# Second attention image by image, with keys and values of images 1 to 7 made inside it

### What is the reference?

```python
def _L1_attn_ref(x, w_qkv, w_proj, qn_w, kn_w):
    B, T, C = x.shape                  # 8, 1024, 128
    HD = 2
    H = C // HD                        # 64
    qkv = x @ w_qkv.T
    q, k, v = jnp.split(qkv, 3, axis=-1)
    heads = lambda t: t.reshape(B, T, H, HD).transpose(0, 2, 1, 3)
    q = _rmsnorm(heads(q), qn_w)
    k = _rmsnorm(heads(k), kn_w)
    v = heads(v)
    scale = np.float32(1.0 / np.sqrt(HD))
    att = jnp.einsum('bhtd,bhsd->bhts', q, k) * scale
    causal = jnp.tril(jnp.ones((T, T), bool))
    att = jnp.where(causal, att, jnp.float32(-1e+30))
    att = jax.nn.softmax(att, axis=-1)
    y = jnp.einsum('bhts,bhsd->bhtd', att, v)
    y = y.transpose(0, 2, 1, 3).reshape(B, T, C)
    return y @ w_proj.T
...
t = t + _L1_attn_ref(_ln_t(t), ...)
t = t + _L1_ffn_ref(_ln_t(t), ...)
```

### What does the change do?

The order of the second attention becomes image by image (a pair is 2 units of one image, `TURN` = 4 pairs an image). Before it, only image 0, the own queries and the own keys are made. Keys and values of image b + 1 are made inside the attention of image b, at fixed chunks of it (`AT_K`, `AT_VAR`, `AT_V`), and share a ring of three slots of two banks with the chunks of scores, which are now 1024 columns (one bank for each of two sets of heads). The exponentials' ring holds two pairs. For the images made inside, the split into bf16 parts and the squares are on VectorE. Queries are loaded by image.

```diff
-BANKS = [[(0, 0)], [(1, 0)], [(0, 1), (0, 7)], [(1, 1), (1, 7)], [(0, 2), (0, 6)], [(1, 2), (1, 6)],
-         [(0, 3), (0, 5)], [(1, 3), (1, 5)], [(0, 4), (1, 4)]]
-NBK = len(BANKS)
-BPC = 3
-NCH = NBK // BPC
...
+CHUNKS = [[(0, 0)], [(0, 1), (0, 7)], [(0, 2), (0, 6)], [(0, 3), (0, 5)], [(0, 4), (1, 4)],
+          [(1, 0)], [(1, 1), (1, 7)], [(1, 2), (1, 6)], [(1, 3), (1, 5)]]
+NCH = len(CHUNKS)
+CW = SETS * HALF
...
+TURN = PAIRS // B
+NF = PAIRS * NCH
...
+WEIGHTED = {0: (0,), 1: (1,), 2: (2,), 3: (3,), 4: (4,), 5: (5,), 6: (6, 7)}
...
+LEAD = 2
+AT_K, AT_VAR, AT_V = 0, 9, 18
...
+def preparing(f):
+
+    b, at = divmod(f + LEAD, NCH * TURN)
+    return (b + 1, at) if b + 1 < B else (None, None)
+
+
+def slots():
+
+    items = [("xc", LAST)]
+    for f in range(-LEAD, NF):
+        if f >= 0:
+            items.append(("chunk", f))
+        b, at = preparing(f)
+        kind = {AT_K: "k", AT_VAR: "var", AT_V: "v"}.get(at)
+        if kind:
+            items.append((kind, b))
+    return items + [("c0", 0), ("va0", 0)]
...
+        def slot(item):
+            return bank(2 * (slot_items.index(item) % 3), 2)
+
+        def slot_free(pe, item):
+
+            i = slot_items.index(item) - 3
+            if i < 0:
+                CD.after(pe, [("kn1", 0), ("n1", 0), ("val", 0)][i])
+                return
+            kind, n = slot_items[i]
+            if kind == "chunk":
+                pe.wait_ge(d_exp, n + 1)
...
             def exponential(f):
 
-                u, c = f // NCH, f % NCH
+                p, c = f // NCH, f % NCH
                 act.wait_ge(d_qk, f + 1)
...
-                act.activation(ring[:, u % 4, c * BPC * HALF:(c + 1) * BPC * HALF], bank(BPC * ((f + 1) % 2), BPC),
-                               ACT.Exp).then_inc(d_exp, 1)
...
+                act.activation(ring[:, p % 2, c * CW:(c + 1) * CW], slot(("chunk", f)), ACT.Exp).then_inc(d_exp, 1)
...
+            for f in range(-LEAD, NF):
+                b, at = preparing(f)
+                if at == AT_VAR + 2:
+                    deviation(b)
+                if at == AT_VAR + 3:
+                    inverse_deviation(b)
+                if at == AT_VAR + 4:
+                    root(ss, "", b)
+                if at == AT_VAR + 5:
+                    inverse_root(ss, "", b)
+                if f >= 0:
+                    exponential(f)
...
+            for f in range(-LEAD, NF + NCH):
+                if 0 <= f < NF:
                     scores1(f)
...
+                if at == AT_K:
+                    slot_free(pe, ("k", b))
+                    CA.after(pe, ("xc", b))
+                    keys1(slot(("k", b)), b, 0)
+                if at == AT_K + 1:
+                    CP.done(keys1(slot(("k", b)), b, 1), ("k", b))
+                if at == AT_VAR:
+                    slot_free(pe, ("var", b))
+                    CD.after(pe, ("sq", b))
+                    CP.done(by_head(half(slot(("var", b)), 0), mean_w[:, 0:NH1], sq), ("vb", b))
+                if at == AT_VAR + 1:
+                    variances(half(slot(("var", b)), 1), b)
+                if at == AT_V:
+                    slot_free(pe, ("v", b))
+                    values_of(slot(("v", b)), b, range(NT // 2))
+                if at == AT_V + 1:
+                    CP.done(values_of(slot(("v", b)), b, range(NT // 2, NT)), ("v", b))
+                if f >= NCH and f % NCH in WEIGHTED:
+                    values1(f // NCH - 1, f % NCH)
...
+            def prepare_image(b, at):
+
+                x = X[:, b, :]
+                if at == AT_K + 1:
...
+                    CD.done(dve.tensor_copy(flat(kc), slot(("k", b))), ("kc", b))
+                if at == AT_K + 2:
...
+                    CD.done(dve.tensor_tensor(sq, x, x, ALU.mult), ("sq", b))
...
+                if at == AT_VAR + 10:
+                    CD.after(dve, ("md", b))
+                    CD.done(dve.tensor_tensor(planes[b % 2][:, 4:6, :], kc, planes[b % 2][:, 2:4, :], ALU.subtract), ("lo", b))
+                if at == AT_V + 2:
+                    values_scaled(b)
```

The queue of SyncE then stores the own queries and the guard, loads the keys of units 0 and 1, and the queries of image 0 (10 loads), before the first scores:

```diff
             sp.wait_ge(d_keys_set, 4)
+            for u in range(2):
+                load_keys(u)
             sp.wait_ge(q_stored, STORES_Q * INC)
...
+            sp.wait_ge(d_set, 3)
+            load_queries(0)
+            for u in range(2, 4):
+                load_keys(u)
+            load_queries(1)
```

More of the change, by code:

```diff
@@ L141 @@
 PICKED = 2
[L144 to L148, removed]
+TURN = PAIRS // B
+NF = PAIRS * NCH
+S_LAST = P - PICKED * 2 * HS * 4
+ATTENDED = [(0, P, OWN * b, OWN * (b + 1)) for b in range(B - 1)] \
+    + [(0, S_LAST, OWN * (B - 1), OWN * B)] + [(s, s + 2 * HS * 4, OWN * (B - 1), OWN * B) for s in (S_LAST, S_LAST + 2 * HS * 4)]
+EARLY_PIECES = B - 1
 VS = 2 * HS + 1
@@ L229 @@
-GUARD_TURN = ITEMS.index(OWN_K) + 3
-def c_orders():
[L234 to L276, removed]
@@ new lines @@
+LAST = B - 1
+LEAD = 2
[13 more added lines that the diff above has]
+    return items + [("c0", 0), ("va0", 0)]
+def c_orders():
+    pe = [("xc", b) for b in range(DRAINED)]
+    pe += [("k", 0), ("own0", 0), ("own1", 0), ("vb", 0), ("va", 0), ("xco", 0), ("qo", 0), ("vbo", 0), ("ko", 0), ("v", 0),
+           ("xc", LAST)]
+    dve = [(n, 0) for n in ("own0", "own1", "e1", "e2", "n0", "n1", "qe1", "qe2", "ke1", "ke2", "rs", "qn0", "qn1",
+                            "kn0", "kn1", "ab", "bd0", "bd", "qrs", "lo", "guard", "qlo", "grs", "glo", "val")]
+    act = [("xc", b) for b in range(DRAINED)]
+    act += [(n, 0) for n in ("sq", "ss", "xco", "sqo", "ls", "sd", "qs", "ks", "hi", "qls", "qsd", "kls", "ksd", "md", "qhi",
+                             "lv", "dsd", "qmd", "ghi", "gmd")] + [("xc", LAST)]
+    pool = [(n, 0) for n in ("go0", "go1", "go")]
+    for b in range(1, B):
+        pe += [(n, b) for n in ("k", "vb", "va", "v")]
+        dve += [(n, b) for n in ("kc", "sq", "ss", "e1", "e2", "n0", "n1", "hi", "rs", "md", "lo", "val")]
+        act += [(n, b) for n in ("lv", "dsd", "ls", "sd")]
@@ L365, in hybrid_kernel @@
         cut = Cut(arena, 0, arena_bytes)
-        V1 = cut([B, NT, NH1 // HS * VS])
+        V1 = cut([2, NT, NH1 // HS * VS])
         in_ring = cut.at
-        sq = [cut([T]) for _ in range(2)]
-        xco, sqo = [cut([T]) for _ in range(2)]
[L370 to L389, removed]
+        ring = cut([2, NCH * CW])
+        Kt = [cut([T], BF16) for _ in range(4)]
+        Oe = [cut([HALF]) for _ in range(2)]
+        kc, ss = [cut([2, HALF]) for _ in range(2)]
+        sq = cut([T])
+        planes = [cut([6, HALF], BF16) for _ in range(2)]
+        dev = cut([NT])
+        den = cut([T])
+        pick = cut([2, HS, 2 * HS * 4])
+        cut = Cut(arena, in_ring + NCH * CW * 4, arena_bytes)
+        xco, sqo = [cut([T]) for _ in range(2)]
+        nq, nko, qs, ks = [cut([2, HALF]) for _ in range(4)]
+        assert cut.at <= in_ring + 2 * NCH * CW * 4
         ga, gb = half(sqo, 0), half(sqo, 1)
@@ L392, in hybrid_kernel @@
         cut = Cut(flat(Yall), 0, B * T * 4)
-        Qt = [cut([B, HS, OWN], BF16) for _ in range(4)]
+        Qt = [cut([NU, HS, OWN], BF16) for _ in range(2)]
+        planes_q = cut([12, HALF], BF16)
+        num = cut([T])
         cut = Cut(flat(X), 0, B * T * 4)
         W1, W2, Wo = [cut([NE, P]) for _ in range(3)]
[L397 to L400, removed]
         cut = Cut(flat(Yall), 0, B * T * 4)
@@ L553, in hybrid_kernel, with tail_bank, load_attended @@
+        def tail_bank(k):
+            item, n = [(("chunk", NF - 1), 0), (("chunk", NF - 1), 1), (("va0", 0), 1), (("c0", 0), 0), (("c0", 0), 1),
+                       (("va0", 0), 0)][k]
+            return half(slot(item), n)
         block = ctx.enter_context(nc.Block())
-        def load_attended(eng, s, b0, b1, loaded, kinds):
+        def load_attended(eng, b):
+            pairs = TURN if b < LAST else TURN - PICKED
             for par in range(2):
[L558 to L566, removed]
+                eng.wait_ge(d_stored[par], (TURN * b + pairs) // 2 * 4 * INC)
+            at, n = slice(OWN * b, OWN * (b + 1)), pairs * 4 * HS * 2
+            of = attn[b, 0:pairs].rearrange("s g (h y) -> (s g) h y", h=HS)[:, :, 0:2 * HALF]
+            eng.dma_start(num[0:n, at], of.rearrange("s h (d y) -> s h d y", d=2)[:, :, :, 0:OWN]).then_inc(e_loaded[b], INC)
+            of = attn[b, 0:pairs, :, (VS - 1) * HALF:].rearrange("s g (h i) -> (s g) h i", h=HS)
+            for d in range(2):
+                eng.dma_start(den[d:n:2, at], of).then_inc(e_loaded[b], INC)
@@ L789, in _ @@
[L789 to L795 removed]
+            CP.after(pool, ("own1", 0))
+            for k in range(2):
+                pool.memset(Qt[k].rearrange("p q h i -> p (q h i)").bitcast(F32), 0.0).then_inc(d_set, 1)
@@ new lines, in _ @@
+            pool.memset(V1.rearrange("p b n (s c) -> p (b n s) c", c=VS)[:, :, VS - 1:VS], 1.0).then_inc(d_set, 1)
+            CP.after(pool, ("vbo", 0))
+            CD.after(pool, ("kn0", 0))
```

(135 more changed lines are left out.)

588 lines of the change are left out of this document (196 added, 392 removed).

### What does the profiler show before the change?

How to read it: one execution, slowest core, us unless ns; L and a number is a source line. 1 busy time by engine, 2 the same in 40 slices (tenths; PEclk the granted TensorE clock), 3 DMA queues, 4 the chain that set the end, 5 groups by cost and what they waited for, 6 DMA issues and landing times. The chain is left out here.

```text
span 1023.1 us, 26434 instructions; the slowest of 8 cores (1017.9 to 1023.1 us)
## 1 busy us (share of the span) xinstructions
PE 953.5 (93%) x11115; PEld 449.4 (44%) x11115; DVE 758.1 (74%) x1337; ACT 816.5 (80%) x912; POOL 110.5 (11%) x138
## 2 busy tenths in 40 slices
PE   5689999999999999999999997986999999999998
PEld 3245455455454554554544533652333333333343
DVE  2659999999899999999999563847555555557834
ACT  3688887888888888888876735758999999999672
POOL 2000000000000000000000004786003003031100
PEclk9599999999999999999999999996999999999999
DMA  6001111111111111111111100477523223221101
GB/s 187 1 22 35 30 43 23 31 34 40 25 28 37 36 30 27 38 36 30 26 39 42 23 22 0 125 228 265 143 77 84 69 65 80 70 75 45 27 1 41
DMA packets 57921, 58.34 MB, mean 57 GB/s; under 512 B 17326, under 2 KB 52468, under 8 KB 57804
## 3 DMA queue, kind: packets, MB, share of 16 engines
q1 hardware_dynamic: 53168, 44.74, 17.3%
q0 software_dynamic: 4624, 11.92, 3.4%
q10 hardware_dynamic: 12, 0.00, 0.0%
HBM read 22.55 MB, written 17.29 MB: 39 GB/s over the span
## 5 line engine op out<-in xcount | busy, mean ns | idle before, releaser
L1441 DVE TENSOR_TENSOR arena<-arena 128x1024 f32<-128x1024 f32 x256 | 300.8, 1218 | 31.6 <-DMA arena<-arena 31.3
L899 ACT ACTIVATE arena<-ps 128x1024 f32<-128x1024 f32 x256 | 249.3, 1032 | 32.9 <-PE ps L1112 30.5
L932 ACT ACTIVATE arena<-ps 128x1536 f32<-128x1536 f32 x192 | 258.5, 1656 | 1.8 <-PE ps L1274 1.8
L1589 DVE TENSOR_TENSOR arena<-arena,mask 128x128 f32<-128x128 f32 x512 | 117.6, 292 | 109.1 <-ACT arena L932 109.0
L1492 DVE TENSOR_TENSOR arena<-ps,arena 128x1024 bf16<-128x1024 f32 x128 | 156.0, 1219 | 28.7 <-PE ps L1082 26.7
L872 ACT ACTIVATE arena<-ps 128x1024 bf16<-128x1024 f32 x128 | 131.1, 1025 | 54.5 <-PE ps L1082 52.7
L1294 PE MATMUL ps<-arena 128*9 128x512 f32 (+7 forms) x2048 | 160.6, 410 | 0.6 <-DVE arena L1589 0.6
L1112 PE MATMUL ps<-arena 32*128 32x256 f32 x2048 | 144.9, 378 | 0.0
L1147 PE MATMUL ps<-arena 128*32 128x256 f32 x2048 | 137.2, 385 | 3.4 <-ACT Yall L884 2.4
L1128 PE MATMUL ps<-arena,same 128*32 128x256 f32 x2048 | 137.6, 386 | 0.0
L1274 PE MATMUL ps<-Yall,arena 51*128 51x512 bf16 (+7 forms) x1024 | 119.4, 292 | 14.3 <-ACT arena L932 9.6
(11 more groups left out here) (193 smaller groups left out, 790.8 us busy)
## 6 DMA issues: line engine op xcount, KB each, us to landing
arena<-arena SPq DMA_DIRECT2D x128, 128.0 KB, 2.7
arena<-kst SPq DMA_DIRECT2D x128, 96.0 KB, 2.3
kst<-arena POOLq DMA_DIRECT2D x7, 768.0 KB, 4.7
X<-in_x SPq DMA_DIRECT2D x8, 512.0 KB, 11.6
kst<-arena POOLq DMA_DIRECT2D x7, 512.0 KB, 5.9
attn<-arena SPq DMA_DIRECT2D x120, 18.0 KB
kst<-arena POOLq DMA_DIRECT2D x7, 256.0 KB, 5.8
qst<-arena SPq DMA_DIRECT2D x12, 128.0 KB, 2.5
```

What stands on the lines that cost most here:

```text
L899: act.activation(slots[:, 2 * duo:2 * duo + 2], pair("scores", 2 * t + duo).rearrange("p (n s q) -> p n s q", n=2, s=2), ACT.Exp, scale=SC ...
L932: act.activation(ring[:, u % 4, c * BPC * HALF:(c + 1) * BPC * HALF], bank(BPC * ((f + 1) % 2), BPC), ACT.Exp).then_inc(d_exp, 1)
L1441: dve.tensor_tensor(e, e, spread_r[g % 2].rearrange("p n q -> p (n q)"), ALU.mult).then_inc(b_norm, 1)
L1589: dve.tensor_tensor(v, v, m, ALU.min).then_inc(d_mask, 1)
```

### How fast was the old version?

| | before |
|---|---|
| median of 3 runs (lowest, highest) | 1025.32 us (1024.94, 1027.3) |
| the profiled execution: time, span | 1025.2 us, 1023.1 us |
| spans of the 8 cores | 1017.9 to 1023.1 us |
| TensorE (PE), weight loads (PEld) busy | 953.5 us (93%), 449.4 us (44%) |
| VectorE (DVE), ScalarE (ACT) busy | 758.1 us (74%), 816.5 us (80%) |
| GpSimd (POOL) busy | 110.5 us (11%) |

### What was predicted before the run?

TensorE was to take over from ScalarE as bound, neither having slack. First exponential at 671 us plus 294 of attention (28 pairs 260, last four 34) gives 965; with the tail unchanged, 1029 us, range 1009 to 1044.

### Did it help?

The kernel now needs 4.9% more time.

| | before | after |
|---|---|---|
| median (lowest, highest) | 1025.67 us (1024.94, 1027.3) | 1076.76 us (1074.87, 1152.89) |
| ratio, 95% interval | | 1.049 (1.0469 to 1.0511) |
| the profiled execution: time, span | 1025.2 us, 1023.1 us | 1076.7 us, 1075.0 us |
| first exponential of the second attention | 698.2 us | 669.1 us |
| last exponential's end | 961 us | 1013.3 us |

The account below looks back on a forecast made before the run.

Parts of the forecast that it names:

- First exponential 27 us sooner, near 671: Start of the second attention: shorter preparation to about 642 us, then queued stores, loads and landings; first exponential near 671.
- Pace of the exponentials, 0.93 us for 1024 columns, 267 us in all: ScalarE in the second attention: 288 exponentials of 1024 columns at 0.93 us each, 267 us against 258 before.
- Small logarithms and roots, 12 us: ScalarE in the second attention: seven small sets, 1.7 us each, add 12 us.
- TensorE needs 9.0 us a pair of units with the preparation against ScalarE's 8.8, so a pair takes 9.3: Second attention: TensorE's own 7.4 us plus 1.6 of preparation; neither engine has slack, so 28 pairs take 260 us.
- The tail keeps its length: After the last exponential, forecast near 965 us against 961.5 before: the rest of the kernel takes as long as before.

### Why was the prediction wrong?

It forecast 1029 us, 4 us slower, and 1076.76 us was measured, 51 us slower. The direction was right and the size was not.

- **First exponential 27 us sooner, near 671.** It held: it starts at 669.1 us, 29 us sooner. The 2 us are a balance of two misses: the queue began at 645 us, where 642 had been put, and from there to the first exponential it took 24 us instead of 29.
- **Pace of the exponentials, 0.93 us for 1024 columns, 267 us in all.** It held: with the preparation left out they take 266.6 us, 8.25 us a pair, and ScalarE has no gap. The Trainium skill, ScalarE: Activation LUTs, What ACT_TABLE_LOAD costs, says that an activation costs a fixed part plus 0.833 ns a column and that consecutive ones overlap; the traces agree, with 1.34 us from start to start for 1536 columns before and 0.917 for 1024 after, 0.83 ns a column. A single one of 1024 columns takes 1.02 us. From the figures of that page of the Trainium skill I estimate 0.95 us from start to start; the measured 0.917 decides.
- **Small logarithms and roots, 12 us.** It held: 0.27, 0.20, 0.62 and 0.62 us an image.
- **TensorE needs 9.0 us a pair of units with the preparation against ScalarE's 8.8, so a pair takes 9.3.** This is the step that failed. A pair takes 11.07 us (44.3 an image). Three terms of it were too small or missing. TensorE's own sum was 0.46 us short: with the scaling moved forward and the variances widened it is busy 9.46 us a pair at full clock (37.8 an image), 7.73 of its own (30.9 without any preparation) and 1.73 for the preparation, where 7.4 and 1.6 had been put; the trace of the kernel before already had 251.54 us for its 32 pairs, 7.9 a pair. The clock was taken as full: in the changed kernel it is 0.92 and TensorE is busy 0.73 us a pair longer. And TensorE was given 0.3 us of waits, where it idles 0.88 us a pair, 0.79 of them for VectorE. The prediction had said that a preparation item holds one of three slots, but it never followed that slot to the engine that frees it: it added up TensorE and ScalarE and did not lay out VectorE's order. That VectorE's lateness isn't a matter of TensorE's load is shown by the kernel with nearly all preparation matmuls left out, where TensorE waited 3.73 us an image for VectorE.
- **The tail keeps its length.** It held: 62 us.

The main cause: the preparation inside the attention costs 76 us (1076.76 us with it, 1000.65 us with it left out), 10.9 us an image, where some 4 us had been forecast (9.3 us a pair against 8.3), and 29 us sooner at the start can't pay for that. In the trace an image is 44.3 us long against 33.0 without preparation: 1.7 us are ScalarE's own small steps, 8.4 are its idle time, nearly all of it for scores, and the rest is overlap that its exponentials lose where they no longer follow one another. The largest piece in the trace, 5.2 of the 8.4 us (3.5 at the wait, 1.7 behind it), is this: VectorE works in its order on the key split, 3.8 us of it within four chunks of 0.93 us, and on masks, before it scales the values that hold a slot; TensorE stands still for 3.2 us an image, and then its clock is at half. Two runs took part of that piece away: with the scaling put ahead of two split steps the kernel took 1054.68 us, and with the split shrunk to 8 columns 1049.5 us, 22 and 27 us of the 76, and an image 40.9 and 40.6 us. In both TensorE still waited 1.1 to 1.4 us an image for the scaling, so the whole piece is probably larger than what they gave back. The clock's part: with the wait at 1.4 us of TensorE's idle time the granted clock stayed at 1.00, after 3.2 us it was 0.50 and the next weighted matmuls took 1.47 instead of 0.83 us. The Trainium skill, TensorE: Matmul & The Clock Gate, What's actually happening, says that "the default state is throttled, and activity releases the throttle"; the trace agrees, with 0.50 behind the idle stretch and 0.99 again after 834, when matmuls had run without a gap. The same page of the Trainium skill, under Architectural detail, says that VectorE takes its instructions strictly in order; here too the trace agrees, since the scaling, ready at 824.7, starts after the subtraction, masks and copy ahead of it, at 827.8.

A smaller piece lies at the variances: their matmuls of 8 columns take 1.95 us, ScalarE waits 0.85 us for them, and the clock falls behind them (0.50 in 858 to 860). Taking 64 columns keeps the clock at 1.00 there. Alone this gained nothing that can be told (1074.00 us, 1073.76 to 1085.54), as the later fall grew; on top of the moved scaling it gained 6 us (1048.56 us).

What stays open: with the scaling moved and the variances widened, 28 of the 76 us are back and 48 are not. An image still takes 39.8 us, 5 more than the 33.0 of the exponentials alone and the 1.7 of the small activations. The trace between 700 and 980 us, with the preparation of six images in it, shows ScalarE waiting 18.6 us for scores and 5.4 us for the variances, 4.0 us an image; 1.8 of these lie at the scaling, and the others stand behind stretches in which TensorE was busy. Over the image TensorE is busy 37.8 of 39.8 us at full clock, more than the 35.7 of ScalarE, and its 6.9 us of preparation are about the 6.8 us by which this image is longer than one without preparation. So TensorE's own work, as the prediction had it, may set most of this rest. That is argued, not shown: no run has VectorE's steps out of the way and TensorE's work reduced at full clock, since with the preparation matmuls left out the clock fell to a mean of 0.84 to 0.88 and the kernel still took 1066 us. A fourth slot wasn't tried, since the scores and the weighted values hold all eight banks.

### What carries over to other kernels?

Before work is moved from a stage of its own into a loop that runs at one engine's pace, add up every engine that takes part in it, at the clock that it will be granted, and then lay the steps of each out in its order: ask for each PSUM slot who frees it and what stands ahead of that step in that engine's program. A step that frees a slot goes first, steps whose result is wanted much later go behind it. Look also at the queue that carries later stores and earlier loads in one order, as moving a store back can hold up a load.

### What did the runs show of the hardware?

- Keeping the clock up in one place can lengthen its fall in another: with 64 columns in the variances the clock went from 0.83 to 1.00 over 10 us and from 0.87 to 0.74 over the next 13, and an image kept its length (44.1 against 44.3 us). A fall of the clock has to be counted over the whole period.
- Taking matmuls away can lower the clock: with nearly all of the preparation's left out, the mean granted clock of an image went from 0.92 to 0.84 and 0.88, and TensorE was still busy over 36 us an image, where the same kernel with no preparation at all keeps it busy 30.9 us at a clock of 1.00.
- A stretch of matmuls in which TensorE is shown busy all the time, but with 8 columns each, is followed by the lower clock (0.50 in 858 to 860 us of the trace); the same number of matmuls with 64 columns takes the same time (2.00 against 1.95 us) and is not followed by it.
- DMA issue of the guard's rows took 4.11 us for six, 5.14 us before, and the queries' stores 10.23 us for twelve, 7.66 us before. The issue of as many stores to the same place on the same queue, from another tile, differs by up to a third from one kernel to the other; the cause wasn't looked for.
